# First stage of a vision tower kernel: table sines left in PSUM, the second heads' tables and rotations moved in order and engine

## What was changed

ScalarE's sines of the second table stay in PSUM, in place of the angles, and VectorE's `tables` multiplies them from there into `tab2`; a new semaphore `s_cos` orders ScalarE's last sine of a half. The angle per step is written to PSUM as well as to SBUF (one more small operation), and the first half's angles are formed from the PSUM copy. The first half's sine table is now multiplied ahead of its cosine table. The second half's two table products move from before the rotations to behind the powers of units 0 and 1. The second half's six rotation operations go from VectorE to GpSimd, one behind the work of each of its units 1 to 6. TensorE's first transpose waits for the second sine table, since it writes the same PSUM banks.

```diff
--- before.py
+++ after.py
@@ -134,7 +134,7 @@
 
         s_in, s_c, s_const, s_dve, s_re, s_im, s_expm, s_square, s_pool, s_ab, s_turn = (
             sem("a_" + n) for n in ("in", "c", "const", "dve", "re", "im", "expm", "square", "pool", "ab", "turn"))
-        s_mag, s_phase, s_trig, s_tab, s_a = (sem("a_" + n) for n in ("mag", "phase", "trig", "tab", "a"))
+        s_mag, s_phase, s_cos, s_trig, s_tab, s_a = (sem("a_" + n) for n in ("mag", "phase", "cos", "trig", "tab", "a"))
         s_v1, s_v, s_wp, s_wd, s_mm, s_tr, s_tok, s_mean, s_sq, s_std, s_rs, s_nrm, s_trn, s_hi, s_lo = (
             sem("a_" + n) for n in ("v1", "v", "wp", "wd", "mm", "tr", "tok", "mean", "sq", "std", "rs", "nrm", "trn", "hi", "lo"))
         s_out, s_ev = ([sem(f"a_{n}{s}") for s in two] for n in ("out", "ev"))
@@ -229,9 +229,30 @@
                 tt(dst[rows, :], of[rows, :], inverse_square[rows, :], ALU.mult).then_inc(s_ab, 1)
             pool.wait_ge(s_ab, 4)
             pool.wait_ge(s_c, 32)
+
+            def rotations(part):
+
+                hs = heads(1)
+                e_re, e_im = tab1[:, hs, 0:TI], tab2[:, hs, 0:TI]
+                a_, b_ = bc(a[:, hs], TI, 2), bc(b[:, hs], TI, 2)
+                if part == 0:
+                    pool.wait_ge(s_tab, 4)
+                    chain.mark(tt(a1[:, hs, :], a_, e_re, ALU.mult))
+                if part == 1:
+                    chain.after(tt(at[:, hs, :], b_, e_im, ALU.mult))
+                if part == 2:
+                    tt(a1[:, hs, :], a1[:, hs, :], at[:, hs, :], ALU.add).then_inc(s_a, 1)
+                if part == 3:
+                    pool.wait_ge(s_a, 3)
+                    chain.mark(tt(a2[:, hs, :], b_, e_re, ALU.mult))
+                if part == 4:
+                    chain.after(tt(at[:, hs, :], a_, e_im, ALU.mult))
+                if part == 5:
+                    tt(a2[:, hs, :], a2[:, hs, :], at[:, hs, :], ALU.subtract).then_inc(s_a, 1)
+
             for u in range(UNITS):
                 s, ch, cut = u % 2, channels(u), channels(u, 0, CUT)
-                pool.wait_ge(s_tab, 1 + 2 * u // UNITS)
+                pool.wait_ge(s_tab, 2 if u < UNITS // 2 else 4)
                 pool.wait_ge(s_trig, 2)
                 if u >= 2:
                     pool.wait_ge(s_mm, 2 * (u - 1))
@@ -241,6 +262,8 @@
                 nc.gpsimd.tensor_tensor(four(w[s][0], C), bc(a1[:, ch, :], C, 3), bc(cre[:, ch, :], KT, 2), ALU.mult)
                 nc.gpsimd.tensor_tensor(four(w[s][1], C)[:, 0:CUT], bc(a2[:, cut, :], C, 3), bc(cim[:, cut, :], KT, 2),
                                         ALU.mult).then_inc(s_wp, 1)
+                if 1 <= u < 7:
+                    rotations(u - 1)
 
         @block.tensor
         def _(pe):
@@ -263,6 +286,8 @@
                     pe.wait_ge(s_ev[part], u + 1)
                 if u:
                     pe.wait_ge(s_tok, u)
+                else:
+                    pe.wait_ge(s_tab, 3)
                 for i in range(KT):
                     last = nc.tensor.transpose(pt[:, i, :], xt[u % 2][:, i * C:(i + 1) * C, :].rearrange("p c h -> p (c h)"), ident[:])
                 last.then_inc(s_tr, 1)
@@ -301,11 +326,12 @@
                 act.wait_ge(s_phase, k + 1)
                 nc.scalar.activation(tab1[:, hs, 0:2 * TI], tab1[:, hs, 0:2 * TI], ACT.Sin, scale=-TWO_PI, bias=quarter[:])
                 nc.scalar.activation(tab1[0:N, hs, j0], tab1[0:N, hs, j0], ACT.Sin, scale=-TWO_PI, bias=quarter[0:N, :])
-                nc.scalar.activation(tab1[N:P, hs, j0], phase_ps[k][N:P, :, j0], ACT.Sin, scale=TWO_PI)
-                nc.scalar.activation(tab2[:, hs, i], phase_ps[k][:, :, i], ACT.Sin, scale=TWO_PI)
-                nc.scalar.activation(tab2[:, hs, j1], phase_ps[k][:, :, j1], ACT.Sin, scale=half[1][:])
-                nc.scalar.activation(tab2[0:N, hs, j0], phase_ps[k][0:N, :, j0], ACT.Sin, scale=TWO_PI)
-                nc.scalar.activation(tab2[N:P, hs, j0], tab2[N:P, hs, j0], ACT.Sin, scale=-TWO_PI, bias=quarter[N:P, :]).then_inc(s_trig, 1)
+                nc.scalar.activation(tab1[N:P, hs, j0], phase_ps[k][N:P, :, j0], ACT.Sin, scale=TWO_PI).then_inc(s_cos, 1)
+                nc.scalar.activation(phase_ps[k][:, :, i], phase_ps[k][:, :, i], ACT.Sin, scale=TWO_PI)
+                nc.scalar.activation(phase_ps[k][:, :, j1], phase_ps[k][:, :, j1], ACT.Sin, scale=half[1][:])
+                nc.scalar.activation(phase_ps[k][0:N, :, j0], phase_ps[k][0:N, :, j0], ACT.Sin, scale=TWO_PI)
+                act.wait_ge(s_cos, k + 1)
+                nc.scalar.activation(phase_ps[k][N:P, :, j0], tab2[N:P, hs, j0], ACT.Sin, scale=-TWO_PI, bias=quarter[N:P, :]).then_inc(s_trig, 1)
 
             def columns(u, part):
 
@@ -325,7 +351,7 @@
 
             def squares(u):
                 act.wait_ge(s_mean, u + 1)
-                act.wait_ge(s_tab, 2)
+                act.wait_ge(s_tab, 4)
                 if u >= 2:
                     act.wait_ge(s_trn, u - 1)
                 nc.scalar.activation(nrm[u % 2], tok[u % 2][:], ACT.Square, bias=minus_mean[u % 2][:],
@@ -391,6 +417,9 @@
             chain.after(tt(t[2][:], t[1][:], t[0][:], ALU.mult))
             ts(t[2][:], t[2][:], -1.0, None, ALU.mult).then_inc(s_re, 1)
             chain.after(tt(t[3][:], aim, t[0][:], ALU.mult))
+            turns = phase_ps[1][:].rearrange("p h k -> p (h k)")[:, 0:H]
+            chain.mark(ts(turns, t[3][:], 1.0 / (2 * math.pi), None, ALU.mult))
+            chain.wait()
             ts(t[3][:], t[3][:], 1.0 / (2 * math.pi), None, ALU.mult).then_inc(s_im, 1)
             dve.wait_ge(s_im, 1)
             dve.wait_ge(s_const, 3 + 15)
@@ -400,7 +429,7 @@
 
             def phases(k):
                 hs, turn = heads(k), phase_ps[k]
-                chain.after(tt(turn[:], bc(t[3][:, hs], TAB, 2), bc(steps[:], HALF_H, 1), ALU.mult))
+                chain.after(tt(turn[:], bc(turns[:, hs] if k == 0 else t[3][:, hs], TAB, 2), bc(steps[:], HALF_H, 1), ALU.mult))
                 chain.after(ts(tab1[:, hs, :], turn[:], MAGIC, MAGIC, ALU.add, ALU.subtract))
                 chain.after(tt(turn[:], turn[:], tab1[:, hs, :], ALU.subtract))
                 chain.mark(ts(tab1[:, hs, pair].bitcast(I32), turn[:, :, pair].bitcast(I32), 0x7FFFFFFF, None, ALU.bitwise_and))
@@ -416,15 +445,18 @@
             phases(1)
             a, b = t[7], t[8]
 
-            def tables(k):
+            def tables(k, part):
+
                 hs = heads(k)
                 dve.wait_ge(s_trig, k + 1)
-                chain.mark(tt(tab1[:, hs, :], tab1[:, hs, :], mag[:, hs, :], ALU.mult))
-                tt(tab2[:, hs, :], tab2[:, hs, :], mag[:, hs, :], ALU.mult).then_inc(s_tab, 1)
-
-            def rotations(k, part):
-
-                hs = heads(k)
+                if part == 0:
+                    tt(tab2[:, hs, :], phase_ps[k][:], mag[:, hs, :], ALU.mult).then_inc(s_tab, 1)
+                else:
+                    tt(tab1[:, hs, :], tab1[:, hs, :], mag[:, hs, :], ALU.mult).then_inc(s_tab, 1)
+
+            def rotations(part):
+
+                hs = heads(0)
                 e_re, e_im = tab1[:, hs, 0:TI], tab2[:, hs, 0:TI]
                 a_, b_ = bc(a[:, hs], TI, 2), bc(b[:, hs], TI, 2)
                 dve.wait_ge(s_ab, 4)
@@ -435,25 +467,26 @@
                 if part == 2:
                     tt(a1[:, hs, :], a1[:, hs, :], at[:, hs, :], ALU.add).then_inc(s_a, 1)
                 if part == 3:
-                    dve.wait_ge(s_a, 2 * k + 1)
+                    dve.wait_ge(s_a, 1)
                     chain.mark(tt(a2[:, hs, :], b_, e_re, ALU.mult))
                 if part == 4:
                     chain.after(tt(at[:, hs, :], a_, e_im, ALU.mult))
                 if part == 5:
                     tt(a2[:, hs, :], a2[:, hs, :], at[:, hs, :], ALU.subtract).then_inc(s_a, 1)
-                    dve.wait_ge(s_a, 2 * k + 2)
+                    dve.wait_ge(s_a, 2)
 
             dve.wait_ge(s_mag, 1)
-            tables(0)
-            dve.wait_ge(s_tab, 1)
-            tables(1)
+            for part in two:
+                tables(0, part)
+            dve.wait_ge(s_tab, 2)
             for part in range(6):
-                rotations(0, part)
-            dve.wait_ge(s_tab, 2)
+                rotations(part)
             dve.wait_ge(s_c, 32)
 
             def second_factor(u):
                 s, hs = u % 2, channels(u, CUT, UH)
+                if u >= UNITS // 2:
+                    dve.wait_ge(s_a, 4)
                 if u >= 2:
                     dve.wait_ge(s_mm, 2 * (u - 1))
                 tt(four(w[s][1], C)[:, CUT:UH], bc(a2[:, hs, :], C, 3), bc(cim[:, hs, :], KT, 2), ALU.mult).then_inc(s_wd, 1)
@@ -493,10 +526,10 @@
                 if each(-1, k):
                     second_power(k + 1)
                     power(k + 1)
+                if k in (-1, 0):
+                    tables(1, k + 1)
                 if each(3, k):
                     low(k - 3)
-                if 1 <= k < 7:
-                    rotations(1, k - 1)
```

## The program it belongs to

```python
# H, N, S, CH, LEN = (128, 64, 128, 1, 1024); C is the input x of (16, 128, 64, 2)
dt = jnp.exp(log_dt)
Cc = C[..., 0] + 1j * C[..., 1]
Bc = B[..., 0] + 1j * B[..., 1]
A = -jnp.exp(inv_A_real) + 1j * A_imag
dtA = A * dt[:, None]
Cc = Bc[None, :, :] * Cc
Cc = Cc * (jnp.exp(dtA) - 1.0) / A
ell = jnp.arange(L, dtype=jnp.float32)
V = jnp.exp(dtA[:, :, None] * ell)
K = 2.0 * jnp.einsum('chn,hnl->chl', Cc, V).real      # (16, 128, 1024), float32
...
h = K
h = h + attention(layernorm(h))
h = h + ffn(layernorm(h))
```

## Baseline

| | before |
|---|---|
| time, median of 3 | 1905.37 us (1904.93 to 1909.08) |
| profiled execution: time, span | 1913.66 us, 1911.9 us |
| PE busy | 1787.0 us (93%) |
| DVE busy | 1335.3 us (70%) |
| ACT busy | 749.7 us (39%) |
| POOL busy | 992.7 us (52%) |
| start of the first product of this stage (PE) | 62.07 us |
| end of the stage's last operation (DVE, L485) | 192.81 us |
| first matmul of the next stage (PE, L1289) | 194.12 us |

### One profiled run, no edit

One profiled execution on the slowest core, in us unless ns is written; L12 is line 12 of the kernel. 1 busy time (PEld: TensorE's weight loads), 2 busy tenths in 40 slices (PEclk: granted clock), 3 DMA queues, 4 the chain that ended last, 5 costly groups with the idle time before them and its releaser, 6 DMA issues.

```text
span 1911.9 us, 31551 instructions
## 1 busy us (share of the span) xinstructions
PE 1787.0 (93%) x12772; PEld 975.9 (51%) x12772; DVE 1335.3 (70%) x1695; ACT 749.7 (39%) x1072; POOL 992.7 (52%) x675
## 2 busy tenths in 40 slices
PE   0577899999999999999999999999999999999999
PEld 0576566666666656554555344444444444444444
DVE  8996477877788888865555877775665555367775
ACT  4478143433434345431212554544544443112221
POOL 6973043433434333442261366765577776377672
PEclk9998899999999999999999999999999999999999
DMA  2122202111021221126541333333455453533531
GB/s 98 36 75 68 61 15 60 40 37 39 18 88 62 62 75 62 34 99 225 168 138 64 103 113 118 117 115 119 157 155 195 150 170 121 198 131 117 193 114 67
DMA packets 102704, 194.92 MB, mean 102 GB/s; under 512 B 14304, under 2 KB 75488, under 8 KB 92064
## 3 DMA queue, kind: packets, MB, share of 16 engines
q1 hardware_dynamic: 102560, 192.90, 31.4%
HBM read 135.72 MB, written 56.11 MB: 100 GB/s over the span
## 4 chain that ended last, share of the span: by engine, by line
PE 74%; DVE 9%; POOL 2%; issue 2%; ACT 2%; DMA 1%; SPq 0%; DVEq 0%; ACTq 0%
PE acc L1481 13%; PE acc L1483 12%; PE acc L1649 9%; PE acc L1614 4%; PE ps_p L1273 4%; PE ps_p L1275 4%; PE ps_p L1274 4%; PE ps_t L1300 3%; PE acc L1387 3%; PE acc L1388 3%; PE acc L1389 3%; PE ps_p L1289 2%; PE ps_p L1291 2%; PE ps_p L1290 2%; PE ps_l L1490 2%
## 5 line engine op out<-in xcount | busy, mean ns | idle before, releaser
L1127 POOL TENSOR_TENSOR prob<-prob,mx 128x1024 f32<-128x1024 f32 x64 | 121.4, 1897 | 379.8 <-DVE mx L2078 379.8
L1273 PE MATMUL ps_p<-x_hi,w_qk 128*128 128x512 f16 x512 | 194.7, 380 | 0.0
L1274 PE MATMUL ps_p<-x_lo,w_qk 128*128 128x512 f16 x512 | 194.0, 379 | 0.0
L1275 PE MATMUL ps_p<-x_hi,w_qk 128*128 128x512 f16 x512 | 194.0, 379 | 0.0
L1180 POOL TENSOR_TENSOR hidden<-up,hidden 128x512 f16<-128x512 f32 x80 | 91.0, 1159 | 144.3 <-ACT hidden L1907 144.0
L1289 PE MATMUL ps_p<-w_v,x_hi 128*128 128x256 f16 x512 | 142.3, 278 | 7.2 <-PEq L825 3.6
L1132 POOL TENSOR_TENSOR prob<-prob,sm 128x1024 f32<-128x1024 f32 x64 | 120.1, 1896 | 52.9 <-DVE sm L2085 52.9
L1290 PE MATMUL ps_p<-w_v,x_hi 128*128 128x256 f16 x512 | 142.2, 278 | 0.0
L1291 PE MATMUL ps_p<-w_v,x_lo 128*128 128x256 f16 x512 | 142.2, 278 | 0.0
L1741 ACT ACTIVATE pth<-ps_t 128x512 f16<-128x512 f32 x128 | 76.1, 595 | 163.7 <-PE ps_t L1300 163.7
L2330 DVE SCALAR_TENSOR_TENSOR up<-acc,gu_scale,up 128x512 f32<-128x512 f32 x120 | 90.0, 750 | 61.1 <-PE acc L1483 60.0
(11 more groups left out here) (386 smaller groups left out, 4598.0 us busy)
## 6 DMA issues: line engine op xcount, KB each, us to landing
q_raw<-in_gu_q SPq DMA_DIRECT2D x42, 1024.0 KB, 6.3
hid_parts<-hidden_parts SPq DMA_DIRECT2D x16, 1376.0 KB, 6.8
hidden_parts<-hidden SPq DMA_DIRECT2D x42, 512.0 KB, 3.5
down_raw<-in_down_q SPq DMA_DIRECT2D x22, 512.0 KB, 3.6
w_raw<-in_w_qk SPq DMA_DIRECT2D x8, 1024.0 KB, 4.8
h_tokens<-n_tok SPq DMA_DIRECT2D x16, 512.0 KB, 3.7
o_parts<-ot SPq DMA_DIRECT2D x32, 256.0 KB, 2.3
wv_raw<-in_w_o SPq DMA_DIRECT2D x8, 1024.0 KB, 4.9
```

The costliest lines, as they stand in the source:

```text
L1127: nc.gpsimd.tensor_tensor(prob[s % 2][p][:], prob[s % 2][p][:], bc(mx[p][:], H, 2), ALU.subtract).then_inc(s_sub[p], 1)
L1273: nc.tensor.matmul(out[:], w[:, j % 2, m, 0, at], xn_hi[:, k, tok], start=(k == 0), stop=False)
L1274: nc.tensor.matmul(out[:], w[:, j % 2, m, 0, at], xn_lo[:, k, tok], start=False, stop=False)
L1275: last = nc.tensor.matmul(out[:], w[:, j % 2, m, 1, at], xn_hi[:, k, tok], start=False, stop=(k == KT - 1))
```

## Timing with the edit

The edit hardly moved the run time (-0.22%).

| | before | after |
|---|---|---|
| time, median of 20 each | 1906.58 us | 1902.14 us (1899.07 to 1906.28) |
| ratio | | 0.9978, 95% interval 0.9971 to 0.9985 |
| profiled execution: time, span | 1913.66, 1911.9 us | 1905.31, 1903.5 us |
| start of the first product | 62.07 us | 54.60 us |
| end of the stage's last operation | 192.81 us | 187.46 us |

The kernel is 4.4 us faster by the medians. The two profiled executions differ by 8.4 us, since the one of before lies well above the median of its kernel (1913.66 us against 1906.58). Of the 8.4 us, 5.3 lie in this stage; the rest lies behind it, where the two kernels are the same.

What follows compares the result with a forecast made beforehand. The prediction took GpSimd's chain of small operations to bound the start, and VectorE and GpSimd nearly alike to bound the units. Its terms, -8 + 4 + 1.5 - 2, about 4.5 us less, gave 1900.9 us, range 1895.5 to 1905.0.

Steps and rivals of the forecast that it cites:

- The cause: Ahead of unit 0, VectorE operations on two SBUF operands stretch some GpSimd operations to 2.5 us, their like taking 0.46.
- four terms: Start -8 us, table products between units +4, rotations on GpSimd +1.5, regained behind them -2: about 4.5 us less.
- About 8 us less ahead of unit 0, the first product near 54.: At the start, L187, L218, L219, L227 and part of L229 run at about 0.5 us; rotations from about 43.3.
- 4 us paid back for the table products between the units.: Between units, two 2.35 us products, half covered by other waits, plus GpSimd's first rotation waiting for the second: 4 us.
- Nothing to 3 us lost in units 2 to 7 by the move of the rotations.: In units 2 to 7, GpSimd gains 7 to 9 us of rotations, becoming the tighter engine; VectorE loses 5.8 us.
- both engines bound the units nearly alike: In the units before the change, VectorE was busy 33.7 of 36 us and GpSimd 32.3, so both bound it.
- 1 to 2 us regained behind them, where the sum took 2.: Behind units 2 to 7, where VectorE leads again, 1 to 2 us come back; counted as -2.
- The stage's end moves the rest one for one.: The change acts in the first tenth of the span; that stage's end shifts everything behind it equally.
- The other side.: Over six units, VectorE's SBUF operations stretch GpSimd's rotations to 2.5 us each, 15 us, ending near 1909; slower had chance 0.08.

## Looking back

### Why the prediction was right, and which of its steps were not

The prediction was 1900.9 us, 4.5 us less than 1905.37, faster by over 0.2% with a chance of 0.58. Measured were 1902.14 against 1906.58 us: 4.4 us less, ratio 0.9978 (0.9971 to 0.9985). Faster is shown; that it is by over 0.2% isn't, since the interval spans that line. The cause was forecast rightly. That the sum met the measurement to 0.1 us is in part luck, since two of its four terms missed, in opposite directions.

**The main cause.** GpSimd's chain of small operations, which makes the rotations' coefficients, was being held by VectorE operations that read two SBUF operands. With the sines and the first half's angles read from PSUM most of these holds are gone: GpSimd's L187 took 0.53 us in place of 2.54, L218 0.45 in place of 2.50, L227 0.53 in place of 2.46, and the coefficients came at 43.8 in place of 51.1 us. With the reads from PSUM alone, without the new order and the move to GpSimd, the kernel took 1904.60 against 1908.24 us (0.9983, 0.9971 to 0.9994): 3.6 us, where the whole change gave 4.4. With the sines alone put back into SBUF and all else as changed, L227 took 2.46 us again and the kernel 1906.41 us, the time of the kernel before (ratio 0.9999, 0.9989 to 1.0010), though there a part of the loss may be a lower clock. The other two parts do less. The new order of the second half's table products gives 3.7 us at the start and takes them back by unit 2. The move of the rotations to GpSimd gives 1.4 to 2.7 us in units 2 to 8, which the times don't resolve. The Trainium skill, page "SBUF — State Buffer", section "Who interferes with whom", says that a VectorE instruction with two SBUF inputs contends with a GpSimd instruction that reads SBUF, one waiting until the other is done, and that one with at most one SBUF input (outside VectorE's 2-port modes) doesn't. This case's traces agree: the same 128x2048 product held L227 for 2.46 us with both inputs in SBUF and left it at 0.53 with one in PSUM.

**About 8 us less ahead of unit 0, the first product near 54.** Right: 7.47 us, and 54.60. The rotations were forecast from 43.3 and started at 43.88. The four whole operations named (L187, L218, L219, L227) gave 8.0 us. The part of L229 that was to run at about 0.5 didn't: it took 3.96 us in place of 3.70, beside the cosine product, which still reads two SBUF operands. And the chain began at 14.81 us in place of 14.26; its start lies between 14.31 and 14.84 in the traces of the other kernels. The reads alone brought the first product only 3.45 us forward, to 58.62, since VectorE's own table products for the second half then stood between the coefficients (43.55) and the rotations (49.45). The other 4.0 us of the 7.47 came by moving these products behind units 0 and 1.

**4 us paid back for the table products between the units.** The size was right, its mechanism in part not. The sum of the powers was 7.47 us ahead at unit 0 and 3.64 at unit 2: 3.8 us. The prediction put a good part of it on GpSimd's first rotation waiting for the cosine table. It does wait (4.6 us), but with the rotations back on VectorE, where GpSimd doesn't wait, unit 2 ended at 69.80 and, in a second execution, 70.09, against 69.52. GpSimd's operation then started beside the cosine product and was held to 4.08 us in place of 1.92. And with both products put back ahead of the rotations, the first product came 3.74 us later and unit 2 at 69.69. So the reordering of the second half's tables gives 3.7 us at the start and takes all of it back by unit 2 where the rotations are GpSimd's. Where they are VectorE's, 0.9 to 1.1 us of it is left at unit 2 (69.80 and 70.09 against 70.94). GpSimd's wait by itself doesn't set the price, since unit 2 came no earlier without it.

**Nothing to 3 us lost in units 2 to 7 by the move of the rotations.** Wrong in sign. That GpSimd would be the full engine was right: 35.92 busy of 36 us, with VectorE at 21.90 and waiting 1.9 us a unit for it. The six rotations took 9.7 us there (1.07 to 1.87 each). The forecast had 7 to 9; the row that it named, 1.48 us for 384 columns, would give 11.8 for six of 512. But units 2 to 8 took 42.78 us in place of 44.20, 1.4 us less. With the rotations back on VectorE they took 45.11 and 44.19 us in two executions, and unit 8's sum ended at 114.91 and 114.28 in place of 112.30. With the table products put back ahead of the rotations in both, they took 45.29 us with VectorE's rotations and 42.62 with GpSimd's. The step that failed is that both engines bound the units nearly alike. VectorE was the tighter one, 33.7 to 34.9 busy of 36 us in every trace in which it had these rotations, and GpSimd had 3.7 us idle in those 36 of the kernel before, of which all but 0.1 were filled.

**1 to 2 us regained behind them, where the sum took 2.** Not seen. From unit 8 to unit 15 the profiled executions took 51.45 us before and 53.10 after. The granted clock of TensorE was 0.97 of full speed before and 0.90 after in that stretch, and a group of 16 products took 3.6 us in place of 1.95 twice after and once before. One kernel run twice had its stage ends 3.8 us apart, and over all eight traces this stretch took 51.76 to 53.10 us with GpSimd's rotations and 51.08 to 53.53 with VectorE's, so the difference can't be put on the change.

**The stage's end moves the rest one for one.** Only roughly. From the first matmul of the next stage to the end of the span, where all kernels are the same, the profiled executions took 1717.8 us before, 1714.7 after and 1710.4 to 1716.6 in the six others. This scatter is larger than the whole effect, so single executions can't show it; the medians and the marks in the stage do.

**The other side.** Each GpSimd rotation stretched to 2.5 us, for 1909 us in all, didn't come: the longest was 1.87. Of the sum's four terms, -8 + 4 + 1.5 - 2, the first two were near (7.47 and 3.83) and the errors of the last two nearly cancelled: units 2 to 8 came out 2.9 us better than its 1.5, and units 8 to 15 were 1.65 us slower where 2 us were to be regained. The stage's tail, which has no term, gave 1.9 us in these two executions (3.41 us ahead at unit 15, 5.35 at the stage's end).

### What to carry to other kernels

Where some of a row of small GpSimd operations take five times as long as their like, as here, look for the VectorE operation that runs beside them and count its SBUF inputs. If one input comes from PSUM anyway, let the step before it leave its result there; that cost VectorE nothing here (2.29 against 2.35 us) and gave GpSimd 2 us each time. Moving work from ahead of a loop into a loop that is full on the same engine mostly moved the start here: judge such a change at a later mark, not at the first matmul. Work taken off the fullest engine of the loop made the units shorter (by 1.4 to 2.7 us in the traces), though the engine that got it needed more time for it (9.7 us against 5.8).

### What the runs showed of the hardware that was not expected

- The held instruction is the longer one in the trace, not an idle one: GpSimd's L259 shows 4.08 us busy where 1.92 is its own time, VectorE's first rotation 2.44 where 0.69 is. Starting first by the trace doesn't settle which of the two is held when both start together: with the rotations back on VectorE, GpSimd's record began at 60.91 us, 0.01 us ahead of that of VectorE's cosine product, and GpSimd's was the longer.
- TensorE's lost clock lies in the first 220 us of the kernel; from 220 us on the granted clock is 1.00 of full speed in all eight traces. Ahead of that it moves between its two levels, 2.4 and 1.2 GHz (it was 0.50 from 189 to 194 us in the kernel before), while TensorE is busy 65 to 82% of the time (before: 30.31 of the 40 us from 80 us on, 32.84 of the next 40, 19.43 of the 30 from 160 on), and the places differ between executions. In the stretch from 210 to 220 us, in the next stage, it was 0.66 in the profiled execution of before and 1.00 in that of after. TensorE had been busy 13.47 and 13.21 of the 16 us ahead of it. It is one visible part of why those two spans lie 8.4 us apart and the medians only 4.4. These are the rows of before and of after (columns PE, PEld, DVE, ACT, POOL, PEclk, DMA, GB/s):

```profile
210.00:220.00 10.00, 8.87 (x52) 6.59 (x53) 4.08 (x7) 3.23 (x4) 0.00 (x0) 0.66 0.63 154
```

```profile
210.00:220.00 10.00, 10.00 (x56) 5.25 (x54) 1.44 (x2) 1.29 (x2) 0.00 (x0) 1.00 0.40 152
```
